# Last 33 frequencies of the recurrence computed channel-major, and their parts turned through a DRAM scratch

### Which function is being tuned?

```python
# x: (8, 64, 161, 400) = batch, channels C, frequencies F, time T
u = x.transpose(0, 3, 1, 2).reshape(b * t, c, f)     # 161 "states", sequence over the 64 channels
K = 2.0 * einsum('hn,hnl->hl', Cbar, exp(dtA * arange(64))).real
y = causal_convolution_over_channels(u, K) + u * Dskip[:, None]
y = gelu(y, approximate=False)
y = einsum('ch,bhl->bcl', Wout, y) + bout            # 161 -> 322 frequencies
y = y[:, :161] * sigmoid(y[:, 161:])
x = y (back to (b, c, f, t)) + x
g = sigmoid(conv1x1(layernorm(x, w0, b0), Wg, bg))   # norms over channels and frequencies
x = conv1x1(x, Wi, bi)
y = conv(layernorm(x * g, w1, b1), Wc, bc)           # three taps over frequency
```

### What does the change do?

The 21 frequency groups are worked in a new order: the five that hold frequencies 128 to 160 come first (UNIT_GROUPS), and the lags they need are computed first (LAG_ORDER). For these five the Toeplitz block is the stationary operand and x the moving one, so that the output has channels on partitions. ScalarE makes high parts and GpSimd low parts of it there; SyncE stores high, low and high again to a DRAM scratch (27 transfers a chunk, rows of 400 bytes) and loads it back as blocks of 112 rows by four channels by 100 tokens into four slots, with the frequencies on partitions. ScalarE copies each block to zrT. The second transposes and the copies of `last_parts` are gone. x is loaded one group a transfer. The later tokens of chunk 0 are issued by ScalarE after all weights have landed and the Toeplitz blocks are cleared. The last output group of a chunk is evacuated inside the next chunk's mixing.

```diff
...
+KR_LOADED = 112
+RSLOTS = 4
+FIRST_REST = H0 // (2 * GP)
+REST_UNITS = NG - FIRST_REST
+RING_UNITS = REST_UNITS - 1
+UNIT_GROUPS = list(range(FIRST_REST, NG)) + list(range(FIRST_REST))
+REST_HIGHS_AT = 6
...
-TOEP_AT = [0, GP] + [KPAIRS * k for k in range(1, NKCH)] + [PAIRS]
...
             def load_x(j, r, u):
-                g = r * XSLOTS + slot
-                n_pairs = sum(pairs_of(g + i) for i in range(n))
+                at = r * XSLOTS + slot
+                g = UNIT_GROUPS[at]
-                    sp.wait_ge(s4d_done, g + n)
+                    sp.wait_ge(s4d_done, at + n)
-                    sp.wait_ge(s4d_done, NG * j + g + n - XSLOTS)
-                dst = xring[:, slot:slot + n, :, :].rearrange("p s m t -> p (s m) t")[:, 0:n_pairs, :]
-                sp.dma_start(dst, xc[j, :, GP * g:GP * g + n_pairs, :]).then_inc(x_in[u], 16)
+                    sp.wait_ge(s4d_done, NG * j + at + n - XSLOTS)
+                sp.dma_start(xring[:, slot, 0:pairs_of(g), :], xc[j, :, GP * g:GP * g + pairs_of(g), :]).then_inc(x_in[u], 16)
+            def store_rest(j, u):
+                if u == 0 and j:
+                    for s in range(RSLOTS):
+                        sp.wait_ge(rest_in[s], 16 * (NLG // RSLOTS) * j)
+                g = FIRST_REST + u
+                stored_by = rest_stored[u % 2 if u < RING_UNITS else 2]
+                for kind, src, ready in ((0, rest_h, rest_highs_ready), (1, rest_l, rest_lows_ready), (2, rest_h, rest_highs_ready)):
+                    sp.wait_ge(ready, REST_UNITS * j + u + 1)
+                    for h in range(2 if freqs_of(g) > 1 else 1):
+                        row = HR * kind + 2 * GP * u + h
+                        sp.dma_start(bass.AP(zdram.tensor, row * C * TK, [[TK, C], [2 * C * TK, pairs_of(g)], [1, TK]]),
+                                     src[u][C * h:C * h + C].bitcast(F32)).then_inc(stored_by, 16)
+            def load_rest(j, i):
+                if j == 0 and i == 0:
+                    sp.wait_ge(rest_ones_stored, 16)
+                if i == 0:
+                    for s in range(2):
+                        sp.wait_ge(rest_stored[s], ring_stores(j + 1, 0))
+                    sp.wait_ge(rest_stored[2], 16 * 3 * (j + 1))
+                if i >= RSLOTS:
+                    sp.wait_ge(rest_evacuated, NLG * j + i - RSLOTS + 1)
+                elif j:
+                    sp.wait_ge(rest_evacuated, NLG * j)
+                elif i:
+                    sp.wait_ge(s4d_done, NG)
+                if i in (2, 3):
...
+            for u in range(2, REST_UNITS):
+                store_rest(0, u)
...
                 if more:
+                for i in range(2 if j else 0, NLG):
+                    load_rest(j, i)
+                if more:
+                    store_rest(j + 1, 0)
+                    store_rest(j + 1, 1)
+                    for u in range(2, REST_UNITS):
+                        store_rest(j + 1, u)
                 for step in range(NG + 3):
+                    if more and step == BLOCKS_AT:
+                        load_rest(j + 1, 0)
+                        load_rest(j + 1, 1)
                     if more and step == 1:
...
+            def rest_low(j, u):
+                pool.wait_ge(rest_highs_ready, REST_UNITS * j + u + 1)
+                pool.tensor_tensor(rest_l[u], rest_z[u], rest_h[u].bitcast(F32), ALU.subtract).then_inc(rest_lows_ready, 1)
+            rest_low(0, 0)
+            rest_low(0, 1)
...
                         for g in range(GSLOTS, NG):
+                            if not tail and g == REST_HIGHS_AT + 2:
+                                rest_low(j + 1, 2)
+                                rest_low(j + 1, 3)
...
                 for g in range(NG):
+                    if g == 0 and not tail:
+                        for s in range(2):
+                            pool.wait_ge(rest_stored[s], ring_stores(j + 2, 0))
...
-            for r0, r1 in zip(TOKEN_ROWS, TOKEN_ROWS[1:]):
-                act.dma_start(x1[r0:r1, F_EARLY:F, :], xt[0, r0:r1, F_EARLY:F, :]).then_inc(first_tokens_in, 16)
...
+            act.wait_ge(weights_in, 16 * 7)
+            for r0, r1 in zip(TOKEN_ROWS, TOKEN_ROWS[1:]):
+                act.dma_start(x1[r0:r1, F_EARLY:F, :], xt[0, r0:r1, F_EARLY:F, :]).then_inc(first_tokens_in, 16)
...
-                act.activation(kpad[0:HQ, KCH * k:KCH * k + n, C - 1:2 * C - 1],
+                act.activation(kpad[0:HQ, lag_range(k), C - 1:2 * C - 1],
-            def gelu(j, g):
+            def gelu(j, u):
+                g = UNIT_GROUPS[u]
-                act.wait_ge(s4d_done, NG * j + g + 1)
-                act.activation(z[0:TK, :, 2 * GP * g:2 * GP * g + nf],
-                               ps[0:TK, conv_bank(j, g), 0:C * nf].rearrange("p (h l) -> p l h", h=nf),
-                               ACT.Gelu).then_inc(gelu_done, 1)
+                act.wait_ge(s4d_done, NG * j + u + 1)
+                if u < REST_UNITS:
+                    if j:
+                        act.wait_ge(rest_lows_ready, REST_UNITS * j)
+                    act.activation(rest_z[u], ps[:, conv_bank(j, u), 0:TK * pairs_of(g)].rearrange("p (n t) -> p n t", t=TK),
+                                   ACT.Gelu).then_inc(gelu_done, 1)
+                else:
+                    act.activation(z[0:TK, :, 2 * GP * g:2 * GP * g + nf],
+                                   ps[0:TK, conv_bank(j, u), 0:C * nf].rearrange("p (h l) -> p l h", h=nf),
+                                   ACT.Gelu).then_inc(gelu_done, 1)
+            def rest_high(j, u):
+                act.wait_ge(gelu_done, NG * j + u + 1)
+                if j:
+                    act.wait_ge(mixing_done, NSUB * j)
+                if u >= RING_UNITS:
+                    if j:
+                        act.wait_ge(rest_stored[2], 16 * 3 * j)
+                elif j or u >= 2:
+                    act.wait_ge(rest_stored[u % 2], ring_stores(j, u))
+                act.activation(rest_h[u], rest_z[u], ACT.Copy).then_inc(rest_highs_ready, 1)
             def gate_high(j, g, halves=(0, 1)):
...
-                        act.wait_ge(rest_transposed, NLG * j + i + 1)
-                        act.activation(zrT[0:KR, i % 2, :, :],
-                                       ps[0:KR, i % 2, 0:LG * TK].rearrange("p (l t) -> p l t", l=LG),
-                                       ACT.Copy).then_inc(rest_evacuated, 1)
-                        if i + 2 < NLG:
-                            last_parts(i + 2)
+                        act.wait_ge(rest_in[i % RSLOTS], 16 * (NLG // RSLOTS * j + i // RSLOTS + 1))
+                        act.activation(zrT[0:KR, i % 2, :, :], rest_rows[i % RSLOTS][0:KR], ACT.Copy).then_inc(rest_evacuated, 1)
...
+                    if not tail and g == REST_HIGHS_AT:
+                        rest_high(j + 1, 2)
...
                 for i in range(pairs_of(g)):
-                    x = xring[:, g % XSLOTS, i, :] if j or g < XSLOTS else x_first[g // XSLOTS][:, GP * (g % XSLOTS) + i, :]
-                    ins = pe.matmul(ps[0:TK, conv_bank(j, g), P * i:P * i + P], x,
-                                    toep[:, GP * g + i, :], start=True, stop=True)
+                    x = xring[:, u % XSLOTS, i, :] if j or u < XSLOTS else x_first[u // XSLOTS][:, GP * (u % XSLOTS) + i, :]
+                    if u < REST_UNITS:
+                        ins = pe.matmul(ps[:, conv_bank(j, u), TK * i:TK * i + TK], toep[:, GP * g + i, :], x,
+                                        start=True, stop=True)
+                    else:
+                        ins = pe.matmul(ps[0:TK, conv_bank(j, u), P * i:P * i + P], x,
+                                        toep[:, GP * g + i, :], start=True, stop=True)
...
-                            ins = pe.transpose(ps[:, 2 + i % 2, TK * c:TK * c + TK], z[0:TK, LG * i + c, 0:H0],
+                            ins = pe.transpose(ps[:, 2 + i % 2, TK * c:TK * c + TK], z[0:TK, LG * i + c, :],
-                        pe.wait_ge(rest_lows_ready, NLG * j + i + 1)
-                        if i == (1 if j else 0):
-                            pe.wait_ge(ones_set, j + 1)
-                        if i >= 2:
-                            pe.wait_ge(rest_evacuated, NLG * j + i - 1)
-                        for c in range(LG):
-                            ins = pe.transpose(ps[0:KR, i % 2, TK * c:TK * c + TK], zr[0:TK, (i + 1) % 2, c, :],
-                                               ident[0:TK, 0:TK])
-                        ins.then_inc(rest_transposed, 1)
...
-            dve.wait_ge(s4d_done, NG)
-            dve.memset(zr[:, :, :, 3 * HR:KR], 1.0).then_inc(ones_set, 1)
+            def evacuate(j, q):
+                n = pairs_of(q)
+                dve.wait_ge(conv_done, NG * j + q + 1)
+                dve.wait_ge(out_stored[q % OSLOTS], stored(j, q // OSLOTS))
+                dve.tensor_tensor(oring[:, q % OSLOTS, 0:n, :],
+                                  ps[:, 4 + q % 2, 0:TK * n].rearrange("p (n t) -> p n t", n=n),
```

(127 more changed lines are left out.)

20 lines of the change are left out of this document (3 added, 17 removed).

### What does the profiler show before the change?

One profiled execution on the slowest core, in us unless ns is written; L12 is line 12 of the kernel. 1 busy time (PEld: TensorE's weight loads), 2 busy tenths in 40 slices (PEclk: granted clock), 3 DMA queues, 4 the chain that ended last, 5 costly groups with the idle time before them and its releaser, 6 DMA issues.

```text
span 687.7 us, 13708 instructions; the slowest of 8 cores (682.5 to 687.7 us)
## 1 busy us (share of the span) xinstructions
PE 616.3 (90%) x4768; PEld 589.3 (86%) x4768; DVE 458.9 (67%) x1008; ACT 450.5 (66%) x977; POOL 408.7 (59%) x469
## 2 busy tenths in 40 slices
PE   0289898999899999999889999999899999699697
PEld 0239898899889999899889999899889999699587
DVE  6283475768775577678765577588765577578675
ACT  7145776678766766688766666588766666388443
POOL 1032499656375599566375699466375699366264
PEclk9997999999999999999999999999999999899799
DMA  8848700110077700100087600100186100000023
GB/s 195 195 127 135 170 1 2 43 31 2 1 227 221 207 2 1 49 25 1 18 248 209 182 2 1 50 23 2 41 267 204 61 0 2 0 1 1 1 109 135
DMA packets 40252, 54.93 MB, mean 80 GB/s; under 512 B 17766, under 2 KB 29760, under 8 KB 39728
## 3 DMA queue, kind: packets, MB, share of 16 engines
q1 hardware_dynamic: 40064, 51.16, 26.7%
q10 hardware_dynamic: 120, 2.89, 2.0%
HBM read 37.11 MB, written 16.93 MB: 79 GB/s over the span
## 4 chain that ended last, share of the span: by engine, by line
PE 72%; DMA 9%; DVE 7%; POOL 6%; issue 3%; ACT 2%; SPq 1%; DVEq 0%; POOLq 0%; ACTq 0%
PE ps L934 9%; PE ps L785 8%; PE ps L860 6%; PE ps L861 5%; PE ps L862 5%; PE ps L822 5%; PE ps L827 4%; PE ps L823 4%; PE ps L824 4%; PE ps L845 4%; POOL x L514 4%; DMA G<-in_bi_dram 4%; DMA out_dram<-turn 4%; PE ps L909 3%; PE ps L808 3%
## 5 line engine op out<-in xcount | busy, mean ns | idle before, releaser
L514 POOL TENSOR_TENSOR x<-x,turn 100x322 f32<-100x322 f32 x128 | 158.8, 1264 | 20.7 <-DVE turn L1219 19.9
L493 POOL TENSOR_TENSOR gates<-G,gates 64x256 fp32r<-64x256 f32 x168 | 119.9, 714 | 85.2 <-ACT gates L605 78.2
L540 POOL TENSOR_TENSOR parts<-turn,parts 128x400 fp32r<-128x400 f32 (+1 forms) x84 | 85.6, 1020 | 66.7 <-ACT parts L694 65.6
L1219 DVE TENSOR_TENSOR turn<-ps,turn 100x322 f32<-100x322 f32 x128 | 63.2, 494 | 63.7 <-ACT turn L614 63.4
L614 ACT ACTIVATE turn<-ps 100x322 f32<-100x322 f32 x128 | 56.3, 441 | 68.1 <-PE ps L827 67.9
L860 PE MATMUL ps<-gates,parts 128*100 128x256 f32 x324 | 96.4, 298 | 3.1 <-DVE parts L1237 1.7
L861 PE MATMUL ps<-gates,parts 128*100 128x256 f32 x324 | 92.1, 284 | 0.0
L862 PE MATMUL ps<-gates,parts 128*100 128x256 f32 x324 | 91.7, 283 | 0.0
L822 PE MATMUL ps<-Wh,parts 128*100 128x322 f32 x256 | 83.4, 326 | 2.9 <-DVE parts L1209 2.1
L1304 DVE TENSOR_TENSOR turn<-ps,w1c 128x400 f32<-128x400 f32 (+1 forms) x84 | 46.9, 558 | 51.6 <-PE ps L909 48.2
L694 ACT ACTIVATE parts<-turn 128x400 fp32r<-128x400 f32 (+1 forms) x84 | 44.2, 526 | 56.5 <-DVE turn L1304 56.1
(11 more groups left out here) (152 smaller groups left out, 1550.8 us busy)
## 6 DMA issues: line engine op xcount, KB each, us to landing
out_dram<-turn SPq DMA_DIRECT2D x80, 200.0 KB, 2.9
xring<-in_xc_dram SPq DMA_DIRECT2D x30, 400.0 KB, 5.5
x<-in_xt_dram SPq DMA_DIRECT2D x60, 192.0 KB
x<-in_xt_dram ACTq DMA_DIRECT2D x1, 2712.0 KB
toep<-kdram SPq DMA_DIRECT2D x8, 224.0 KB, 6.8
xring<-in_xc_dram SPq DMA_DIRECT2D x7, 200.0 KB, 6.6
G<-in_xc_dram SPq DMA_DIRECT2D x1, 1400.0 KB, 11.5
turn<-in_xc_dram SPq DMA_DIRECT2D x1, 1250.0 KB, 14.0
```

What stands on the lines that cost most here:

```text
L493: pool.tensor_tensor(gates[r, GL + at:GL + at + n, r], G[r, GP * g:GP * g + n, :], gates[r, GH + at:GH + at + n, r].bitcast(F32), ALU.subt ...
L514: pool.tensor_tensor(dst, dst, glu[s % 2][0:TK].rearrange("p c f -> p f c"), ALU.add).then_inc(residual_added, 1)
L540: pool.tensor_tensor(vl[:, g % VSLOTS, 0:n, :], vw[:, g % 2, 0:n, :], vh[:, g % VSLOTS, 0:n, :].bitcast(F32), ALU.subtract).then_inc(v_low ...
```

### What were the times without the change?

| | before |
|---|---|
| time, median of 3 runs | 691.43 us (689.63 to 693.46) |
| profiled execution: time, span | 689.59 us, 687.7 us |
| busy share PE / DVE / ACT / POOL | 90% / 67% / 66% / 59% |
| chain that ended last | PE 72%, DMA 9%, DVE 7%, POOL 6%, issue 3%, ACT 2% |
| DMA | 54.93 MB, mean 80 GB/s; 40252 packets |
| x for the ring, 400 KB a transfer | 5.5 us from issue to landing |
| recurrence matmuls (L785, ring) | 542 records, 71.1 us |
| transposes of the second block (L808) | 256, 33.9 us |
| first product with Wh in chunk 0 | 76.00 us |

### Faster or slower?

The kernel now needs 5.7% more time.

The changed kernel took 736.81 us in the median of four runs (729.85 to 744.17), against 691.26 us before: 1.057 times as long, 95% interval 1.052 to 1.063. In some runs one die is disturbed, here in two of the four (741.42 and 744.17 us, the latter profiled), so every ratio is from the other runs alone while a median time counts all, and stages are read on core 3, of the undisturbed die, or as medians of eight cores.

The account below looks back on a forecast made before the run. Mixing in chunks 1 to 3 was taken as bound by TensorE. Gains of 23 + 1 + 2 + 1.5 us, less 17 lost and 1 for added ScalarE work, gave about 9.5 us: 682 us, range 668 to 695.

Parts of the forecast that it names:

- Start: Start of chunk 0: first block near 83 us, behind 27 stores and x loads, where mixing began near 76; 7 us net lost.
- Weights earlier: Start: the large token transfer issued later lets the lags begin up to 15 us earlier; 7 us gain expected.
- Blocks behind x in chunks 1 and 2: Mixing, chunks 1 and 2: third block queues behind x loads, ScalarE holds back sigmoids; about 5 us each, 10 lost.
- Transposes: Mixing: removing turned-parts transposes, four in 0.36 us, gives about 23 us over 16 groups in four chunks.
- Between the end of a convolution and mixing: Three chunk boundaries: no wait for an output store ahead of the first low parts; about 0.7 us gained at each.
- added ScalarE work: Whole kernel: work added to ScalarE, counted as 1 us lost.
- The other side: Start: chunk 0's first block lands 20 us late, later blocks late too, 697 us; slower overall was given 0.20.

### Why was the prediction wrong?

The change was forecast to make the kernel 1.4% faster, 682 us; it is 5.7% slower. The saving in mixing was nearly as forecast, and so was the stall in chunks 1 and 2. What failed is the start: the stores of chunk 0 to the DRAM scratch were given no time of their own.

**Main cause.** Mixing of chunk 0 begins 38 us late: its first product that needs the last 33 frequencies comes at 113.6 us against 75.4 before (medians of eight cores). From 78 to 112 us TensorE is 2.72 us busy and DMA 95%. Cutting chunk 0's scratch stores to 16 rows each and reading its blocks (the turned data that mixing loads, four channels in each) from x, with all waits and orders kept (the last 33 frequencies of chunk 0 are then left out), brought that product to 91.4 us and the kernel from 1.057 to 1.023 of the time before. With ScalarE's large transfer of chunk 0's tokens issued as early as before, the blocks loaded ahead of x and the last stores moved up, full stores in place of 16-row ones cost 16.1 us of start and 2.3% of the time. So the DRAM detour of chunk 0 is the main cause, and its full-size stores are the largest part, 16 to 22 us. That holds their transfer, the waits on it and 6 to 7 us of longer issuing (19.5 us in place of 12.5 to 13.3).

**Start: the forecast was 7 us net, it is 38.** The prediction saw the first block wait for the stores and for 1.4 MB of x and put it at 83 us, but it never multiplied the stores out. Three things were put at nothing or too small:

- Transfer of the stores. One frequency's row of one channel is 400 bytes, and chunk 0 stores 99 x 64 = 6336 of them, 2.5 MB. The DMA view of the changed kernel in the stretch of the scratch stores (65 to 75 us, core 3; packets, MB, share of 16 engines):

```profile
DMA packets 3800, 1.32 MB, mean 132 GB/s; under 512 B 3800, under 2 KB 3800, under 8 KB 3800
## 3 DMA queue, kind: packets, MB, share of 16 engines
q1 hardware_dynamic: 3800, 1.32, 116.5%
```

  At 3800 packets in 10 us, 6336 would take 17 us, an estimate. A share above 100% means that packets of one engine overlap in the record, so their recorded times are more than the engine's time: 1.165 x 10 us x 16 / 3800 = 49 ns for each. Of the 3800, 2751 are rows of 400 bytes, 59 ns each on average; the others are shorter, with 22 ns. This is no fixed price of such a row. With full stores the rows of 400 bytes took 48 to 81 ns (means of single cores in four kernels), with 16-row stores, 432 rows in all, 24 to 33 ns. The prediction could have had a first estimate from the kernel before, where Toeplitz loads in rows of 256 bytes filled 48 to 60 us (the same view, core 3):

```profile
q1 hardware_dynamic: 6015, 1.53, 78.2%
```

  That is 0.782 x 12 us x 16 / 6015 = 25 ns each, so some 10 us for 6336, too little but not nothing. The Trainium skill, "DMA: Bandwidth & Descriptors", section "Specifications", puts the smallest transfer for full rate at 512 bytes and says that below it the engines read, modify and write. The trace agrees that these rows are slow where many are under way, but not where few are: at 24 to 33 ns a row of 400 bytes moved 12 to 17 bytes a ns, beside 14 for the token rows of 28,928 bytes (2.0 us). Which part of the time is due to that rule no run here separates.
- Issuing. SyncE spends 0.61 us on each real store, 19.5 us in all, and 0.42 us on one of 16 rows. With 16-row stores, tokens early, blocks ahead of x and the last stores moved up, the start was still 12.8 us late. The chain of one of its cores holds 13.3 us of issuing stores and 8.8 us from the issue of the first block, behind the tokens, to its landing; no run takes these away, so their part of the 12.8 us is read from the chain and not shown.
- Slots. ScalarE's high parts of the third and fourth of the five moved groups go to slots that earlier stores still read. It stood 15.8 us for them, and the recurrence ended at 78.2 us in place of 71.8. With 16-row stores it ended at 71.4.

**Weights earlier: forecast 7 us gained, gave 2.** ScalarE's large transfer of chunk 0's tokens was issued after the weights, so that these land sooner and the lags, from which the Toeplitz blocks are made, can start sooner. The wait for the weights did go from 30.5 to 13.4 us and the lags came 15 us earlier. But the first lag store then took 20.6 us to land, and the recurrence began one us later than before (core 3; half a us in the median). In the kernel before, issuing the tokens late alone made it 0.3% faster (687.1 us, interval of the ratio 0.995 to 0.999). In the changed kernel putting them back early moved the start by 4 us and the time by nothing measurable. The same megabytes still passed ahead of the Toeplitz loads, as the prediction said; what it had too large is the gain. The Trainium skill, "DMA: Bandwidth & Descriptors", section "Queues, rings and completion order", says that each DMA engine takes turns between the queues it has work for, a packet at a time. The trace agrees that two queues share the engines at once: from 24 to 32 us ScalarE's queue, with the token rows, had 75.3% of the engines' time with 51 packets, SyncE's 21.4% with 63. How many rows an engine moves in one turn it does not show.

**Blocks behind x in chunks 1 and 2: right in kind, a bit larger.** The third block was forecast to queue behind the loads of x and to cost 5 us in each of the two chunks. Loading the first four blocks ahead of x took 6.3 and 5.6 us off these two stages, and with 7.8 us at the start brought the ratio from 1.057 to 1.026. Part of the 6 us is the granted clock, which the forecast left out: after TensorE had stood idle for 4.9 us in chunk 1, it fell to half, the lower of its two levels, for 6.8 us, with matmuls at 0.27 us in place of 0.15. With blocks ahead of x the longest pause behind the start of that stage was 0.6 us and the clock did not fall.

**Transposes: right, a bit smaller.** The second transposes were to give back 0.36 us a group, 5.8 us a stage. Chunk 3, which nothing disturbs, went from 47.7 to 43.0 us, 4.7 us; groups come every 2.73 us where they came every 3.10. Chunk 0's went from 53.5 to 48.0. With nothing in the way that would be some 20 us in four chunks and not 24. Between the end of a convolution and mixing 0.5 to 0.6 us was saved at each boundary, where 0.7 was forecast, but the convolution stages grew by 0.9 to 1.5 us each in chunks 0 to 2, which took that back. Some 0.6 us of the growth is work that moved: with the new order of groups TensorE makes 72 products of the recurrence in a convolution stage where it made 66 (core 3, 9.35 us busy for 8.70), and 6 fewer in gating, which got no shorter. The loss of 1 us forecast for added ScalarE work was not seen: ScalarE is busy 427 us where it was 450.

**The other side.** The strongest adverse way named was the right one, the first block late with later blocks behind it. It was put at 20 us and 697 us; the first product came 30 us after the forecast 83.

### What carries over to other kernels?

A turn through DRAM is not free because DMA is idle on average: count its rows, take the time of a row from a stretch of the trace with rows as short and as many under way (in a quiet stretch these rows took 24 to 33 ns, in the crowd 48 to 81), and ask whether there is other work to hide it behind at every place where it happens. In chunks 1 to 3 the stores ran beside gating; in chunk 0 nothing stood between the recurrence and mixing, and most of it showed. And a transfer that an in-order engine waits for belongs ahead of prefetches that nobody waits for yet.

### What did the runs show of the hardware?

- Rows of 400 bytes stored to DRAM took 24 to 33 ns each in the record when there were 432 of them, and 48 to 81 ns when there were 6336. Rows of 128 bytes that were stored among them went from 13 to 15 ns to 17 to 44 ns. Rows of 256 bytes read from DRAM took 25 ns.
- SyncE's issue of a store of 256 rows took 0.61 us, of one with 16 rows 0.42 us; with full queues single issues took up to 2.24 us.
- 34 us of near idleness kept TensorE's granted clock at half (0.50) throughout. Inside mixing 4.9 us of idle TensorE came before a drop to half for 6.8 us; with blocks ahead of x the longest pause there was 0.6 us and no drop came.
